# Feed-forward weights of an expert block: high halves moved by transfers that SyncE issues, low halves copied by ScalarE

## The diff under test

A row of the weights is laid out as high half, bias, low half, so that high half and bias are one stretch of 516 columns. SyncE issues a transfer of these alone, one for each block, behind the row load of the block after it; it reads the expert's number from a second packed table that VectorE makes. ScalarE copies the 512 columns of the low half itself, at the place where it issued the transfer. TensorE waits for both. The loop of SyncE's issues is unrolled at the start of each pass.

```diff
-W1ROW = 2 * FC1 + 4
+HIGH = FC1 + 4
+W1ROW = HIGH + FC1
...
+            def high_weights(n, j, e):
+
+                sp.wait_ge(actT_ready, LEAD + 2 * (n - WBUFS + 1))
+                carry_wait(sp)
+                sp.dma_start(w1_now[j % WBUFS][:, 0:HIGH].bitcast(F32), w1_parts[:, bass.ds(e, 1), 0:HIGH].bitcast(F32).rearrange("p a c -> p (a c)")).then_inc(w1_in[j % WBUFS], 16)
...
+            def turn(k, i):
+
+                experts = sp.value_load(table_s[0:1, bass.ds(i, 1)], min_val=0, max_val=EXPERTS ** XBUFS - 1)
+                for j in range(XBUFS):
+                    load_rows(k, i, j)
+                    high_weights(XBUFS * i + j - 1, (j - 1) % XBUFS, (experts >> (3 * j)) & (EXPERTS - 1))
...
+            for j in range(XBUFS):
+                load_part(turns, j, 0)
+                if j <= WBUFS:
+                    n = PH + j - 1
+                    high_weights(n, n % XBUFS, expert_at(n))
+            for j in range(XBUFS):
+                sp.wait_ge(added[j], SW_LEAD + 32 * turns)
+            for j in range(XBUFS):
+                load_part(turns, j, 1)
+                if 2 <= j < XBUFS - 3:
+                    n = PH + j + 2
+                    high_weights(n, n % XBUFS, expert_at(n))
+            sp.wait_ge(experts_ready, LEAD + 2)
+            with sp.Fori(turns + 1, TOPK * turns) as i:
+                turn(1, i)
...
                 act.wait_ge(actT_ready, LEAD + 2 * (n - WBUFS + 1))
                 carry_wait(act)
-                act.dma_start(w1_now[j % WBUFS][:].bitcast(F32), w1_parts[:, bass.ds(e, 1)].bitcast(F32).rearrange("p a c -> p (a c)")).then_inc(w1_in[j % WBUFS], 16)
+                nc.scalar.copy(w1_now[j % WBUFS][:, HIGH:W1ROW], w1_parts[:, bass.ds(e, 1), HIGH:W1ROW].bitcast(F32).rearrange("p a c -> p (a c)")).then_inc(low_ready, 1)
...
                 pe.wait_ge(w1_in[j % WBUFS], LEAD + 16 * (XBUFS // WBUFS * i + j // WBUFS + 1))
+                pe.wait_ge(low_ready, LEAD + n + 1)
```

More of the change, by code:

```diff
@@ L261, in build @@
         tiles_end = sb("tiles_end", [1, EXPERTS]); passed = masked[0][0:1].rearrange("p a b -> p (a b)")[:, 0:PH * EXPERTS].rearrange("p (t e) -> p t e", e=EXPERTS)
-        tab_zero = sb("tab_zero", [1, EXPERTS]); tab_e = sb("tab_e", [1, TOPK, PH]); tab_e7 = sb("tab_e7", [1, TOPK * PH + XBUFS]); powers = sb("powers", [1, XBUFS]); tab_p = sb("tab_p", [1, TOPK * PH // XBUFS, XBUFS]); tab_p1 = sb("tab_p1", [1, TOPK * PH // XBUFS]); table_p = sb("table_p", [1, TOPK * PH // XBUFS], I32); tab_b = sb("tab_b", [1, PH])
+        tab_zero = sb("tab_zero", [1, EXPERTS]); tab_e = sb("tab_e", [1, TOPK, PH]); tab_e7 = sb("tab_e7", [1, TOPK * PH + XBUFS]); powers = sb("powers", [1, XBUFS]); tab_p = sb("tab_p", [1, TOPK * PH // XBUFS, XBUFS]); tab_p1 = sb("tab_p1", [1, TOPK * PH // XBUFS]); table_p = sb("table_p", [1, TOPK * PH // XBUFS], I32); table_s = sb("table_s", [1, TOPK * PH // XBUFS], I32); tab_b = sb("tab_b", [1, PH])
         block_row = sb("block_row", [1, PH]); ends_f = sb("ends_f", [1, TOPK, EXPERTS + 1]); tiles_9 = sb("tiles_9", [1, TOPK, EXPERTS + 1])
@@ L274, in build @@
         w1_now = [sb(f"w1_now{i}", [D, W1ROW], F32R) for i in range(WBUFS)]
-        b1_now = [w1_now[i][:, 2 * FC1:W1ROW].bitcast(F32) for i in range(WBUFS)]
+        b1_now = [w1_now[i][:, FC1:HIGH].bitcast(F32) for i in range(WBUFS)]
         pad_rows = sb("pad_rows", [S, 2, 2, ROW])
@@ L323, in build @@
         filled_start = led_sem("filled_start"); ends_ready = led_sem("ends_ready")
-        table_own = led_sem("table_own"); table_ready = led_sem("table_ready"); packs_ready = led_sem("packs_ready")
+        table_own = led_sem("table_own"); table_ready = led_sem("table_ready"); packs_ready = led_sem("packs_ready"); experts_ready = led_sem("experts_ready"); low_ready = led_sem("low_ready")
         xt_in = [led_sem(f"xt_in{i}") for i in range(XBUFS)]
@@ L420, in load_rows, with expert_at @@
                 sp.dma_start(xt[j], xs[k][bass.ds(first, BLK)].rearrange("(p r) c -> p r c", r=2)).then_inc(xt_in[j], 16)
+            def high_weights(n, j, e):
+                sp.wait_ge(actT_ready, LEAD + 2 * (n - WBUFS + 1))
+                carry_wait(sp)
+                sp.dma_start(w1_now[j % WBUFS][:, 0:HIGH].bitcast(F32), w1_parts[:, bass.ds(e, 1), 0:HIGH].bitcast(F32).rearrange("p a c -> p (a c)")).then_inc(w1_in[j % WBUFS], 16)
+            def expert_at(n):
+                return sp.value_load(table_e[0:1, n:n + 1], min_val=0, max_val=EXPERTS - 1)
             def load_part(i, j, part):
@@ L435, in _ @@
             load_codes(2, 0)
-            sp.dma_start(w1_parts[:, :, FC1:2 * FC1].bitcast(F32), a["w1"].rearrange("p (e c) -> p e c", e=EXPERTS)).then_inc(s_w1, 16)
-            sp.dma_start(w1_parts[:, :, 2 * FC1:W1ROW].bitcast(F32), a["b1"].rearrange("p (e c) -> p e c", e=EXPERTS)).then_inc(s_b1, 16)
+            sp.dma_start(w1_parts[:, :, HIGH:W1ROW].bitcast(F32), a["w1"].rearrange("p (e c) -> p e c", e=EXPERTS)).then_inc(s_w1, 16)
+            sp.dma_start(w1_parts[:, :, FC1:HIGH].bitcast(F32), a["b1"].rearrange("p (e c) -> p e c", e=EXPERTS)).then_inc(s_b1, 16)
             sp.dma_start(w2[:], a["w2"]).then_inc(s_w2, 16)
@@ new lines, in _ @@
+            sp.wait_ge(s_trash, 16 * 16)
+            sp.wait_ge(s_b1, 16)
+            sp.wait_ge(s_w1hi, EXPERTS)
+            sp.wait_ge(table_ready, LEAD + 1)
+            for n in range(WBUFS):
+                high_weights(n, n, expert_at(n))
+            for par in range(2):
+                sp.wait_ge(scattered[par][0], SW_LEAD + 16 * GB * octets)
+            for j in range(XBUFS):
+                load_rows(0, 0, j)
+                if j > WBUFS:
+                    high_weights(j - 1, j - 1, expert_at(j - 1))
@@ new lines, in _ @@
+            sp.wait_ge(experts_ready, LEAD + 1)
+            with sp.Fori(1, turns) as i:
+                turn(0, i)
+            for par in range(2):
+                sp.wait_ge(scattered[par][1], SW_LEAD + 16 * GB * octets)
+            sp.wait_ge(table_ready, LEAD + 2)
+            for j in range(XBUFS):
[5 more added lines that the diff above has]
+                sp.wait_ge(added[j], SW_LEAD + 32 * turns)
@@ L462, in _ @@
+            for j in range(XBUFS):
+                load_part(turns, j, 1)
[5 more added lines that the diff above has]
+                turn(1, i)
+            n = TOPK * PH - 1
+            high_weights(n, n % XBUFS, expert_at(n))
             for j in range(XBUFS):
@@ L560, in step @@
                     pool.wait_ge(s_w1hi, i + 1)
-                    pool.tensor_tensor(w1_parts[:, i, FC1:2 * FC1], w1_parts[:, i, FC1:2 * FC1].bitcast(F32),
+                    pool.tensor_tensor(w1_parts[:, i, HIGH:W1ROW], w1_parts[:, i, HIGH:W1ROW].bitcast(F32),
                                        w1_parts[:, i, 0:FC1].bitcast(F32), ALU.subtract).then_inc(s_w1lo, 1)
@@ L757, in step @@
                     act.wait_ge(s_w1, 16)
-                    nc.scalar.copy(w1_parts[:, i, 0:FC1], w1_parts[:, i, FC1:2 * FC1].bitcast(F32)).then_inc(s_w1hi, 1)
+                    nc.scalar.copy(w1_parts[:, i, 0:FC1], w1_parts[:, i, HIGH:W1ROW].bitcast(F32)).then_inc(s_w1hi, 1)
                 elif kind == "mix":
@@ L1089, in make_table @@
                 V.tensor_copy(table_p[:, ms], tab_p1[:, ms]).then_inc(packs_ready, 1)
+                dve.wait_ge(packs_ready, LEAD + k + 1)
+                rs = slice(k * PH // XBUFS + 1, (k + 1) * PH // XBUFS)
+                ahead = tab_e7[:, XBUFS * rs.start - 1:XBUFS * rs.stop - 1].rearrange("p (m j) -> p m j", j=XBUFS)
+                link_table(V.tensor_tensor(tab_p[:, rs], ahead, powers[:].unsqueeze(1).broadcast_to([1, rs.stop - rs.start, XBUFS]), ALU.mult))
+                link_table(V.tensor_reduce(tab_p1[:, rs], tab_p[:, rs], AX, ALU.add))
+                V.tensor_copy(table_s[:, rs], tab_p1[:, rs]).then_inc(experts_ready, 1)
             def rest(n, z):
@@ L1378, in fc1 @@
                     cols = slice(side * HID + f * 128, side * HID + (f + 1) * 128)
-                    lows = slice(FC1 + side * HID + f * 128, FC1 + side * HID + (f + 1) * 128)
+                    lows = slice(HIGH + side * HID + f * 128, HIGH + side * HID + (f + 1) * 128)
                     ins = three(ps[:, bank[z], f * BLK:(f + 1) * BLK], w1_now[j % WBUFS][:, cols], w1_now[j % WBUFS][:, lows],
```

## What the kernel has to compute

```python
logits = jnp.einsum('btd,ed->bte', x, router_w) + router_b
topk_val, topk_idx = jax.lax.top_k(logits, 2)
weights = jax.nn.softmax(topk_val, axis=-1)
cw = jnp.einsum('btk,btke->bte', weights, one_hot(topk_idx))
h = jnp.einsum('btd,efd->btef', x, fc1_w) + fc1_b      # d=128, 2 x 256 hidden
h1, h2 = jnp.split(h, 2, axis=-1)
a = jax.nn.silu(h1) * h2
y = jnp.einsum('bteh,edh->bted', a, fc2_w) + fc2_b
out = jnp.einsum('bted,bte->btd', y, cw)               # added to x
```

## The kernel as it stood

| | |
|---|---|
| time, median of 3 runs | 1311.32 us (1310.25 to 1314.24) |
| the profiled execution's own time | 1309.72 us |
| its span | 1307.9 us |
| busy over the span: TensorE, VectorE, ScalarE, GpSimd | 92%, 81%, 73%, 66% |
| weight transfers issued by ScalarE | 144, 514.0 KB each |
| row loads issued by SyncE | 102 and 34, 260.0 KB each |
| DMA moved in all | 184.65 MB, mean 141 GB/s |

### One profiled run, no edit

The page is one execution under the profiler, slowest core; times in us unless marked ns, Lnnn a source line. Parts: engine busy times, 40 slices in busy tenths (PEclk is TensorE's granted clock), DMA queues, the critical chain, the costliest instruction groups (busy, mean ns, idle before and its releaser), DMA issues. The chain is left out here.

```text
span 1307.9 us, 47296 instructions
## 1 busy us (share of the span) xinstructions
PE 1196.9 (92%) x13772; PEld 1027.0 (79%) x13773; DVE 1053.9 (81%) x3980; ACT 955.4 (73%) x3352; POOL 865.8 (66%) x1207
## 2 busy tenths in 40 slices
PE   6889899999999999999999999728999997999995
PEld 4577787787877877788788787617999997899995
DVE  6568988888888888888888887747888885888885
ACT  2788899999999899989999998714555553555552
POOL 6335767767767766776776776765677774667775
PEclk8899999999999999999999999959999998999998
DMA  6141111111111111111111111238999997999994
GB/s 186 66 175 47 46 46 38 57 43 39 53 47 39 47 53 39 39 57 41 38 55 43 39 57 44 68 107 275 318 348 349 329 339 230 313 337 345 346 343 164
DMA packets 95043, 184.65 MB, mean 141 GB/s; under 512 B 18236, under 2 KB 42500, under 8 KB 94852
## 3 DMA queue, kind: packets, MB, share of 16 engines
q1 hardware_dynamic: 54404, 63.45, 15.9%
q10 hardware_dynamic: 20736, 75.80, 15.4%
q0 software_dynamic: 19840, 44.62, 9.6%
HBM read 46.45 MB, written 53.18 MB: 76 GB/s over the span
## 5 line engine op out<-in xcount | busy, mean ns | idle before, releaser
L737 ACT ACTIVATE probs<-ps,neg_max 128x128 f32<-128x128 f32 (+1 forms) x1024 | 336.7, 368 | 1.3 <-DVE neg_max L924 1.3
L609 POOL DMA_INDIRECT xs<-normed,row x256 | 260.8, 1019 | 70.5 <-issue 66.7
L737 ACT ACTIVATION_READ_ACCUMULATOR probs<-ps,neg_max 128x1 f32 x1024 | 240.1, 236 | 0.0
L1209 PE MATMUL ps<-xT_hi,w_now 128*128 128x256 f32 x576 | 178.8, 310 | 18.6 <-DVE xT_lo L1094 9.3
L693 ACT ACTIVATE masked<-ps,w_now 128x256 f32<-128x256 f32 x288 | 121.0, 471 | 74.2 <-PE ps L1211 69.2
L557 POOL TENSOR_TENSOR probs<-probs,inv_sums 128x384 f32<-128x384 f32 x120 | 100.1, 834 | 103.9 <-DVE inv_sums L874 103.2
L1211 PE MATMUL ps<-xT_hi,w_now 128*128 128x256 f32 x576 | 163.4, 284 | 0.0
L1210 PE MATMUL ps<-xT_lo,w_now 128*128 128x256 f32 x576 | 163.3, 284 | 0.0
L1123 DVE SCALAR_TENSOR_TENSOR probsT<-ps,w_now,masked 128x256 f32<-128x256 f32 x288 | 126.1, 479 | 43.7 <-PE ps L1211 29.9
L1391 PE MATMUL ps<-w,probsT 128*128 x1152 | 153.4, 276 | 3.0 <-DVE probsT L1123 3.0
L746 ACT ACTIVATE probsT<-ps,rstd_now 128x512 f32<-128x512 f32 x128 | 88.4, 690 | 83.7 <-PE ps L1321 75.0
(11 more groups left out here) (236 smaller groups left out, 3090.0 us busy)
## 6 DMA issues: line engine op xcount, KB each, us to landing
w_now<-w_parts ACTq DMA_DIRECT2D x144, 514.0 KB
v<-xs SPq DMA_DIRECT2D x102, 260.0 KB
kT<-xs SPq DMA_DIRECT2D x34, 260.0 KB
xs<-pad_rows SPq DMA_DIRECT2D x16, 520.0 KB, 3.2
normed<-h SPq DMA_DIRECT2D x32, 256.0 KB, 2.6
xs<-normed,row POOLq DMA_INDIRECT x256, 2.3
w_parts<-in_w SPq DMA_DIRECT2D x1, 2048.0 KB, 9.5
xs<-probs,v POOLq DMA_INDIRECT x108
```

Of the source, the lines that this page charges most:

```text
L609: pool.indirect_dma_start((xs[0], xs_parts)[k], bass.IndirectOffsetOnAxis(ap=row[par][:, k, j:j + 1].bitcast(U32), axis=0), normed2[par][: ...
L737: ins = nc.scalar.activation(probs_p[par][:, half, slots[n]], ps[:, SCORES + half, slots[n]], ACT.Exp, bias=neg_max[par][:, half, n:n + 1] ...
L1209: T.matmul(dst, w_hi_, x_hi_, start=True, stop=False)
```

## Measured

The edit saved 1.3% of the run time.

The changed kernel takes 1292.76 us (median, 1291.75 to 1293.8) against 1310.78 us for the kernel before beside it: a ratio of 0.9866, interval 0.9845 to 0.9887, about 18 us less. The profiled execution took 1293.8 us with a span of 1292.0 us.

The account below looks back on a forecast made before the run. GpSimd was to set the pace at about 2.6 us a block: about 19 us over 144 blocks, 15 taken, plus 2 to 3 us at the turn, about 17 us in all, giving 1294 us, range 1282 to 1309.

Parts of the forecast that it names:

- The transfer engines stop being the limit (1.9 instead of 2.6 us a block): Feed-forward: weight transfer cut from 514 to 258 KB, a block moves 648 instead of 904 KB, 1.9 instead of 2.6 us.
- the 350 of the kernel before: Feed-forward: the rate of 350 GB/s at which the prediction turned a block's 648 KB into 1.9 us.
- ScalarE's copy of 0.5 to 0.7 us stays hidden: Feed-forward: ScalarE gains a 512-column copy, loses an issue of 0.51 us, reaches about 2.1 us a block, below GpSimd.
- GpSimd sets the new pace of about 2.6 us: Feed-forward: two scatters a block, each 0.96 us plus 0.32 us of issue, set a floor of 2.56 us.
- 15 of a possible 19 us from the passes, since VectorE and TensorE are close behind: Both feed-forward passes: 144 x 0.13 us, about 19 us, of which 15 taken for VectorE and the matrix engine close behind.
- 2 to 3 us at the turn between the passes: Turn between the passes, where a landing scatter releases a row load: a gain of 2 to 3 us.
- The discount of 4 us: Feed-forward passes: only 15 of about 19 us taken, since VectorE and the matrix engine are close behind GpSimd.
- The other side, SyncE's weights behind rows that wait for scatters, about 1325 us: Feed-forward issue order: if this or ScalarE's copy before its cast adds 0.2 us a block, about 1325 us; slower 0.09.

## Looking back

### Why the prediction was right

The main cause: the copies of expert weights within SBUF no longer fill the transfer engines. They were 92 to 99% busy in the feed-forward away from the turn, so row loads and scatters landed late (4.26 and 3.86 us after their issue, in the median) and TensorE and GpSimd ran dry a little in many blocks. With the weight transfer cut from 514 to 258 KB the share is 0.74 to 0.86, they land in 3.00 and 3.09 us, and the blocks run at 2.53 us with few waits. Cutting the transfer alone, with ScalarE still issuing it, took the kernel from 1312.05 to 1286.5 us; moving the issue to SyncE alone, with whole rows, made it slower, 1333.0 us. The gain is the bytes'. The move seems to take back a part of it: 1292.8 us with both, though the intervals of those two ratios overlap (0.9845 to 0.9887 and 0.9769 to 0.9869). From first to last scatter the traces show 391.8 and 384.3 us, but that is one execution each, the slowest of four and the fastest of four.

- *The transfer engines stop being the limit (1.9 instead of 2.6 us a block):* right in the outcome. The size was too good: the bytes a block are as computed (2.53 us at 250 to 261 GB/s is 630 to 660 KB), but in the stretches that ran at that pace the engines' share is 0.79 to 0.86 of 2.53 us, 2.0 to 2.2 us, not 1.9: while busy they moved some 300 to 316 GB/s, and the sum took the 350 of the kernel before. Half the weight bytes don't take half the time.
- *ScalarE's copy of 0.5 to 0.7 us stays hidden:* right. It takes 617 ns and ScalarE is busy about 30 of 40 us, 1.9 us a block where 2.1 was expected. With the issue of the transfer on ScalarE as well, the kernel was still no slower.
- *GpSimd sets the new pace of about 2.6 us:* half right. The pace is better, 2.53 us, and GpSimd's scatters do run end to end at 2 x 1.26 us. But TensorE's 22 matmuls take the same 2.53 us when nothing holds them. With four matmuls a block left out the kernel took 1294.2 us; with one of two scatters left out the second pass still ran at 2.53 us a block. The two engines are level, and only relief of both could show the next limit; VectorE is busy 37 of 40 us.
- *15 of a possible 19 us from the passes, since VectorE and TensorE are close behind:* near in size, not for the reason given. The passes gained 8.3 and 5.5 us, 13.8 in all. What was missing was a hole of 5.95 us in the scatters of the second pass, told next, not VectorE's or TensorE's pace; without it the sum would be some 19.5 us, an estimate. With the hole cut down by a change of SyncE's issues alone the passes gained 17.4 us.
- *2 to 3 us at the turn between the passes:* wrong. The wait at the turn shrank by 1.0 us only, and 15 us after it the hole of 5.95 us opened, in place of one of 4.36 us that the kernel before has 21 us after its turn. SyncE issues eight parts of rows and three weight transfers one after the other, some 1.38 us each, before it comes to the rows of the ninth block. TensorE waits 3.26 us for these and then runs its next block at the lower level of its clock (granted 0.51), 5.3 us instead of 2.5. With the eight row numbers read once instead of twice, the hole shrank to waits of 0.90 and 1.63 us and the time from first to last scatter from 391.8 to 386.9 us. The step that failed counted the transfers' landing at the turn and not the issuing engine's own time, whose order the diff showed. The discount of 4 us happened to cover most of it; that is luck, and it is why 1294 us came so close to 1292.8.
- *The other side, SyncE's weights behind rows that wait for scatters, about 1325 us:* real, but small beside the relief. Of the 7.5 us between the two traces with 258 KB, SyncE's and ScalarE's issue, about 4.9 went with the shorter run of issues at the turn. At 514 KB the move cost 21 us. Why so much more is open. Row loads landed sooner after their issue there (3.65 us) than in the kernel before (4.26 us), so it was the issues that came late: SyncE's row load and weight transfer take 2.2 us of a block at best, and a wait for a scatter is hardly made up. But no run changed the order alone. The 1325 us were 144 blocks of 0.2 us on top of the forecast of 1294; "beyond what is relieved" would have put them on the time before, about 1340 us.

The Trainium skill, "DMA: Bandwidth & Descriptors", section "Issuing engines are not separate DMA queues", says that starting transfers from several engines saves only the time that a sequencer takes to start them, usually small beside the transfer. With whole rows, 324 to 330 GB/s came from one queue here and 334 to 350 from two, all at a share of 0.93 or more, so a second queue brought little bandwidth. But the sequencer's time wasn't small: 1.38 us for each issue at the turn, beside 3.0 us from issue to landing of a row load.

### What to carry to other kernels

Where the transfer engines are full and an engine has idle time in the same loop, a copy within SBUF can move to that engine: it cost nothing here, where ScalarE's loop stayed below the pace. Count what an issuing engine does in order, above all at the turn of a loop: its register loads and issues are a chain, and a request that stands behind others is late whatever the bandwidth. Here that chain took 2.2 us of a block's 2.53, about as near to the pace as VectorE, and the prediction did not count it among the resources. And where two engines stand level, relieving one shows nothing: try each alone before naming the limit.

### What the runs showed of the hardware

- Half the bytes of a transfer within SBUF took more than half the time. ScalarE issues the weights in the kernel before and in the one where only the rows are shorter, and its queue, nearly all of it weights, sent 20736 packets in both; the bytes fell from 75.80 to 38.05 MB, the packets' time from 15.4% of 1307.9 us to 9.2% of 1279.1 us, that is from 201 to 118 us of all 16 engines: 50% of the bytes in 58% of the time. A cost for each packet beside the bytes would do that; no run changed the number of packets, and the other traffic was not the same, so this is not shown.

```profile
q10 hardware_dynamic: 20736, 75.80, 15.4%
```

```profile
q10 hardware_dynamic: 20736, 38.05, 9.2%
```

- The first is the page of the kernel before, the second that of the kernel with the high halves issued by ScalarE (queue, kind, packets, MB, share of 16 engines).
- Behind a wait of 3.26 us TensorE in the kernel after was granted 0.51 of its clock from 1108.40 to 1114.00 us, the lower level of 1.2 GHz, and a matmul of 256 columns took 0.21 us in place of 0.12. So a short hole in its work cost nearly as much again behind it. The kernel before shows the same behind a wait of 2.6 us for a row load: 0.62 from 1123.70 to 1128.10 us.
- The part ahead of the feed-forward isn't steady from one execution to the next: the first scatter of the first pass started between 886.3 and 894.8 us in the seven traces. Differences of a few us in the totals are better read from the first to the last scatter.
